# Forward Legendre products as 64-column tiles, all spectra kept in SBUF, four weight buffers

### Which function is being tuned?

```python
def layer(x, ...):
    y = ln_ch(x, ln1_g, ln1_b)                                  # mean and variance over channels
    xf = rfft(y, axis=-1) * (2 * pi / NLON)                     # longitudes
    xf = einsum('bckm,mlk->bclm', xf, PCT_FWD)                  # latitudes: Legendre, degree l >= order m
    yf = einsum('bihw,oihw->bohw', xf[:, :, :32, :32], w_r + 1j * w_i)
    y = isht(pad(yf))                                           # inverse Legendre, inverse DFT
    y = gelu(y + conv1x1(x, skip_w, skip_b))
    z = ln_ch(y, ln2_g, ln2_b)
    z = conv1x1(gelu(conv1x1(z, fc1_w, fc1_b)), fc2_w, fc2_b)
    return gelu(y + z)

out = x + layer(group_norm(x, groups=32))
```

### What was edited?

The two channels of a pair are separated where the Legendre products are made: `latitudes` uses 64 stationary columns (one order, one of real and imaginary) and writes to one half of the PSUM partitions for even channels and the other half for odd ones. Each call streams only the terms of its order (1 to 32, 33 for the two orders of a chunk) instead of 128 columns. A sample has 128 matmuls in place of 32. Output of a sample is stored by channel in `region_s`, which now holds all 8 samples, so `spec_x` is neither written nor read; `centre` reads it with strides and with a table whose rows are in that channel order (`center_halves`). The weights have a fourth buffer; chunk 0 is now the one with real terms. The inverse table moves from a buffer of its own to `region_s`, and is loaded late. Products are laid out so that a lane holds 8 or 9 neighbouring terms; they are stored in pieces of 4 KB, by ScalarE's queue, from four buffers. For the first sample three slices of the inverse Legendre run ahead of the last chunk's product.

```diff
-    m = CHUNKS - 1 - j
-    return [(m, 0, MODES - m), (CHUNKS + j, MODES - m, CHUNKS - j)]
+    return [(j, 0, MODES - j), (MODES - 1 - j, MODES - j, j + 1)]
...
+LANES = ((0, 9), (9, 17), (17, 25), (25, TERMS))
...
                 for k in range(2):
-                    for e, (m, _, _) in enumerate(chunk_orders(2 * n + k)):
-                        at = m * 2 * TERMS
-                        ins = nc.tensor.matmul(
-                            banks(6 + n % 2, 1)[:, k * 128:(k + 1) * 128],
-                            dft_out[:, 2 * m:2 * m + 2, :].rearrange("p r c -> p (r c)"),
-                            c_leg[:, at:at + 128], start=(e == 0), stop=(e == 1))
+                    for m, t0, terms in chunk_orders(2 * n + k):
+                        for r in range(2):
+                            for e in range(2):
+                                at = (2 * k + r) * TERMS + t0
+                                table = (2 * m + e) * TERMS + t0
+                                ins = nc.tensor.matmul(
+                                    banks(6 + n % 2, 1)[64 * e:64 * e + 64, at:at + terms], dft_out[:, 2 * m + r, :],
+                                    c_leg[:, table:table + terms], start=True, stop=True)
...
-                nc.scalar.activation(x_spec[:, 2 * n:2 * n + 2, :, h, :], poles_at(n), ACT.Copy).then_inc(s_la, 1)
+                nc.scalar.activation(poles_of(s, n), poles_at(n), ACT.Copy).then_inc(s_la, 1)
...
-                    for half in range(2):
-                        store_spectra(PAIRS - 1, half)
...
+            sp.wait_ge(s_dft, B * WAVES)
+            load_weights(3)
+            for j in range(4, CHUNKS - 1):
+                load_weights(j, j - 4)
+            load_weights(CHUNKS - 1, CHUNKS - 4)
             for k in range(LOADS):
                 sp.dma_start(xb[:, k * LOAD:(k + 1) * LOAD], xv[0, :, k * LOAD:(k + 1) * LOAD]).then_inc(s_xb[k], 16)
...
-                    ins = nc.tensor.matmul(banks(6 + k, 1)[:, 0:B * TERMS], c_center[:, :], xm[e][:, k, :],
-                                           start=True, stop=True)
+                    at = (2 * j + k) * TERMS
+                    ins = nc.tensor.matmul(banks(6 + k, 1)[:, 0:B * TERMS].rearrange("p (b t) -> p b t", b=B),
+                                           c_halves[:, :], spec[:, :, at:at + TERMS], start=True, stop=True)
...
+            for j in range(CHUNKS - 1):
+                centre(j + 1)
+                product(j)
+            pe.wait_ge(s_ip, 16)
+            pe.wait_ge(s_xs, CHUNKS)
+            for i in range(3):
+                inverse_slice(0, i, True)
+            product(CHUNKS - 1)
+            inverse_slice(0, 3, True)
...
+            def store_chunk(j):
+                act.wait_ge(s_ya, j + 1)
+                act.wait_ge(s_yd, j + 1)
+                for q, (t0, t1) in enumerate(LANES):
+                    act.dma_start(spec_y[:, j, t0:t1, :].rearrange("b t o -> b (t o)"),
+                                  ys[j % 4][32 * q:32 * q + 16, 0:(t1 - t0) * C]).then_inc(s_yo[j % 4], 16)
...
+            for j in range(CHUNKS):
+                copy_product(j)
+                store_chunk(j)
+                if j == CHUNKS - 3:
+                    act.wait_ge(s_cx, CHUNKS)
+                    act.dma_start(inv_p[0:ROWS_PAD, :, :], inv_legendre).then_inc(s_ip, 16)
+                    act.wait_ge(s_pad, 1)
+                    for e in range(4):
+                        act.wait_ge(s_yo[e], 64 * (CHUNKS - 4) // 4)
+                    load_products(0, CHUNKS - 4, s_yt0)
+            for e in range(4):
+                act.wait_ge(s_yo[e], 64 * CHUNKS // 4)
+            load_products(CHUNKS - 4, CHUNKS, s_yt)
```

More of the change, by code:

```diff
@@ L30 @@
 POLES = CHUNKS // 2
+SLOT_OF = [j % 4 for j in range(CHUNKS - 1)] + [0]
 GROUPS = WAVES + POLES
+LANES = ((0, 9), (9, 17), (17, 25), (25, TERMS))
 STATS = (3, 3, 3, 3, 4)
@@ L41, in chunk_orders, with turn_of, build @@
 def chunk_orders(j):
-    m = CHUNKS - 1 - j
-    return [(m, 0, MODES - m), (CHUNKS + j, MODES - m, CHUNKS - j)]
-def build(nc, x, w_spec, dft, legendre, inv_legendre, inv_dft, ident, group_avg, center, one_sht,
+    return [(j, 0, MODES - j), (MODES - 1 - j, MODES - j, j + 1)]
+def turn_of(j):
+    return sum(SLOT_OF[n] == SLOT_OF[j] for n in range(j + 1))
+def build(nc, x, w_spec, dft, legendre, inv_legendre, inv_dft, ident, group_avg, center, center_halves, one_sht,
           skip_t, fc1_t2, fc2_pad, columns, spec_x, spec_y, out):
@@ L67, in build @@
         dft_out = region_d[:, 0:COMP * C // 2].rearrange("p (k c) -> p k c", k=COMP)
-        x_spec = region_s[:, 0:CHUNKS * 4 * TERMS].rearrange("p (j a s t) -> p j a s t", j=CHUNKS, a=2, s=2)
+        spec = region_s[:, :].rearrange("p (b w) -> p b w", b=B)
         wt = [region[:, at:at + WEIGHTS].rearrange("p (t r o) -> p t r o", t=TERMS, r=2)
-              for region, at in ((region_x, 0), (region_x, WEIGHTS), (region_u, 0))]
+              for region, at in ((region_x, 0), (region_u, 0), (region_x, WEIGHTS), (region_u, WEIGHTS))]
+        xs, ys = [], []
         at = 0
-        xm, xs, ys = [], [], []
         for s in range(2):
-            xm.append(region_s[:, at:at + 2 * B * TERMS].rearrange("p (r k) -> p r k", r=2))
-            at += 2 * B * TERMS
+            xs.append(region_d[:, at:at + TERMS * 24].rearrange("p (t k) -> p t k", k=24))
+            at += TERMS * 24
         for s in range(2):
[L79 to L82, removed]
+            ys.append(region_l[:, s * 9 * C:(s + 1) * 9 * C])
+        for s in range(2):
+            ys.append(region_d[:, at:at + 9 * C])
+            at += 9 * C
+        assert at <= COMP * C // 2
         xb = region_u[:, WEIGHTS:WEIGHTS + PIX]
@@ L109, in build @@
         c_center = sb("c_center", 128)
+        c_halves = sb("c_halves", 128)
         c_dft = sb("c_dft", COMP)
@@ L176, in build @@
         s_oneb = sem("s_oneb")
-        s_xo = sem("s_xo")
-        s_wl = [sem(f"s_wl{s}") for s in range(3)]
-        s_xm = [sem(f"s_xm{s}") for s in range(2)]
+        s_wl = [sem(f"s_wl{s}") for s in range(4)]
         s_xs = sem("s_xs")
@@ L183, in build @@
         s_yd = sem("s_yd")
-        s_yo = [sem(f"s_yo{s}") for s in range(2)]
+        s_yo = [sem(f"s_yo{s}") for s in range(4)]
         s_f1s = sem("s_f1s")
@@ L253, in load_sample @@
                                  xv[s, :, k * LOAD:(k + 1) * LOAD]).then_inc(s_xl[h][k], 16)
[L255 to L263, removed]
             for tile, src in first_loads:
@@ L273, in _, with load_weights @@
             with sp.Fori(1, PAIRS - 1) as p:
-                load_sample(2 * p + 2, 0, False)
-                for half in range(2):
-                    store_spectra(p - 1, half)
-                load_sample(2 * p + 3, 1, False)
-            def load_weights(j, s, mixed):
-                if mixed is not None:
[L282 to L297, removed]
+                for h in range(2):
+                    load_sample(2 * p + 2 + h, h, False)
+            def load_weights(j, mixed=None):
+                if mixed is not None:
+                    sp.wait_ge(s_mix, mixed + 1)
+                sp.dma_start(wt[SLOT_OF[j]], w_spec[j, :, :, :, :]).then_inc(s_wl[SLOT_OF[j]], 16)
             def load_products(b, j0, j1, done):
@@ L302, in load_products @@
                                  spec_y[b + B * r, j0:j1, :, :].rearrange("j t o -> t j o")).then_inc(done, 16)
-            sp.dma_start(inv_p[0:ROWS_PAD, :, :], inv_legendre).then_inc(s_ip, 16)
-            for half in range(2):
-                store_spectra(PAIRS - 2, half)
             sp.wait_ge(s_tr, (B - 1) * BATCHES)
-            load_weights(0, 0, None)
+            sp.dma_start(wt[0][:, 0:MODES, 0, :], w_spec[0, :, 0:MODES, 0, :]).then_inc(s_wl[0], 16)
+            sp.dma_start(wt[0][:, MODES, :, :], w_spec[0, :, MODES, :, :]).then_inc(s_wl[0], 16)
@@ L310, in _ @@
             sp.wait_ge(s_dft, (B - 1) * WAVES)
-            load_weights(2, 2, None)
+            load_weights(1)
             sp.wait_ge(s_tr, B * BATCHES)
-            load_weights(1, 1, None)
-            for half in range(2):
-                store_spectra(PAIRS - 1, half)
-            sp.wait_ge(s_xo, 128 * PAIRS + 128)
-            for j in range(2):
-                load_spectra(j, j, True)
+            load_weights(2)
+            sp.wait_ge(s_dft, B * WAVES)
+            load_weights(3)
@@ L521, in _, with product @@
                 .then_inc(s_f1c, 1)
-            def product(j, e, slot, loaded, first, real=0):
-                pe.wait_ge(s_wl[slot], 16 * loaded)
+            def product(j):
+                e, slot, real = j % 2, SLOT_OF[j], MODES if j == 0 else 0
+                pe.wait_ge(s_wl[slot], 16 * turn_of(j) + (16 if slot == 0 else 0))
                 pe.wait_ge(s_xs, j + 1)
-                if not first:
+                if j >= 2:
                     pe.wait_ge(s_ya, j - 1)
                     pe.wait_ge(s_yd, j - 1)
-                for blk in range((TERMS + 3) // 4):
```

(136 more changed lines are left out.)

38 lines of the change are left out of this document (18 added, 20 removed).

### What does the profiler show before the change?

The page is one execution under the profiler, slowest core; times in us unless marked ns, Lnnn a source line. Parts: engine busy times, 40 slices in busy tenths (PEclk is TensorE's granted clock), DMA queues, the critical chain, the costliest instruction groups (busy, mean ns, idle before and its releaser), DMA issues.

```text
span 1003.4 us, 19530 instructions
## 1 busy us (share of the span) xinstructions
PE 845.0 (84%) x7254; PEld 615.9 (61%) x7254; DVE 579.5 (58%) x1158; ACT 499.4 (50%) x1098; POOL 330.9 (33%) x198
## 2 busy tenths in 40 slices
PE   1499999999955656556799999999999999999994
PEld 1499999999944544445556555565555655556551
DVE  5888777884113322333656666666666666666553
ACT  0789888989711211122135444454444544445563
POOL 2323332133000000000025445454454544545665
PEclk9699999999977977777999999999999999999996
DMA  9534636829959699999204443344433444333432
GB/s 372 200 127 142 197 125 152 191 56 187 376 156 405 246 408 403 406 393 295 50 1 139 157 146 128 146 138 156 143 129 146 138 156 144 129 146 118 155 126 105
DMA packets 63898, 188.90 MB, mean 188 GB/s; under 512 B 21270, under 2 KB 43286, under 8 KB 53526
## 3 DMA queue, kind: packets, MB, share of 16 engines
q1 hardware_dynamic: 63862, 188.42, 53.7%
HBM read 146.20 MB, written 42.21 MB: 188 GB/s over the span
## 4 chain that ended last, share of the span: by engine, by line
issue 35%; PE 18%; POOL 16%; ACT 12%; DMA 10%; DVE 6%; SPq 2%; POOLq 0%; ACTq 0%; DVEq 0%
POOL region_x L410 14%; DMA region_s<-spec_x 9%; ACT region_u L700 6%; PE ps L481 5%; ACT region_d L708 5%; PE ps L537 4%; PE ps L443 3%; PE ps L464 2%; DVE gn_st L839 2%; PE ps L549 2%; POOL l_r L402 2%; SPq L295 1%; DVE region_l L963 1%; PE ps L590 1%; DVE ln_st L873 1%
## 5 line engine op out<-in xcount | busy, mean ns | idle before, releaser
L402 POOL TENSOR_TENSOR l_r<-l_w,minus_half 128x8 f32<-128x8 f32 x64 | 105.5, 1648 | 499.1 <-DVE l_w L1007 499.0
L700 ACT ACTIVATE region_u<-ps,ln_r 128x128 f32<-128x128 f32 x512 | 168.1, 495 | 11.0 <-DVE ln_r L887 11.0
L776 ACT ACTIVATE region_x<-l_r 128x512 f32<-128x512 f32 x64 | 40.2, 629 | 242.9 <-POOL l_r L402 242.9
L410 POOL TENSOR_TENSOR region_x<-region_x,region_u 128x1024 f32<-128x1024 f32 x64 | 151.3, 2364 | 7.7 <-ACT region_x L790 7.7
L388 POOL TENSOR_SCALAR region_x<-region_x,gn_ab 128x1024 f32<-128x1024 f32 x64 | 75.8, 1202 | 162.0 <-DVE gn_ab L866 162.0
L464 PE MATMUL ps<-c_dft,region_u 128*128 128x128 f32 x1024 | 126.3, 280 | 1.2 <-ACT region_u L700 0.9
L992 DVE TENSOR_TENSOR region_x<-ps,region_x 128x1024 f32<-128x1024 f32 x64 | 78.4, 1225 | 81.0 <-PE ps L657 81.0
L464 PEld LDWEIGHTS ps<-c_dft,region_u 128*128 128x128 f32 x1024 | 121.8, 193 | 2.8 <-ACT region_d L708 1.7
L612 PE MATMUL ps<-region_u,skip_s 128*128 128x512 f32 x256 | 120.6, 593 | 1.4 <-DVE region_u L986 1.4
L752 ACT ACTIVATE region_l<-ps 16x1152 f32<-16x1152 f32 (+1 forms) x32 | 34.2, 1068 | 158.2 <-PE ps L537 158.0
L873 DVE BATCH_NORM_STATS2 ln_st<-ps 128x6 f32<-128x256 f32 x256 | 93.2, 411 | 31.0 <-PE ps L443 30.5
(11 more groups left out here) (65 smaller groups left out, 1207.9 us busy)
## 6 DMA issues: line engine op xcount, KB each, us to landing
region_x<-in_w_spec SPq DMA_DIRECT2D x14, 4224.0 KB, 15.5
region_x<-in_x SPq DMA_DIRECT2D x32, 1024.0 KB, 4.8
region_u<-in_x SPq DMA_DIRECT2D x32, 1024.0 KB, 5.4
out_dram<-region_x SPq DMA_DIRECT2D x64, 512.0 KB, 2.9
spec_x<-region_s SPq DMA_DIRECT2D x32, 132.0 KB, 4.2
region_u<-in_w_spec SPq DMA_DIRECT2D x1, 4224.0 KB, 14.8
region_s<-spec_x SPq DMA_DIRECT2D x16, 264.0 KB, 11.6
region_d<-spec_y SPq DMA_DIRECT2D x14, 264.0 KB
```

Of the source, the lines that this page charges most:

```text
L402: nc.gpsimd.tensor_tensor(l2_r[i % 2][:, :], l2_w[i % 2][:, :], minus_half[:, :], ALU.pow)\
L410: nc.gpsimd.tensor_tensor(ob[i % 2], r2[i % 2], xb[:, k * STEP:(k + 1) * STEP], ALU.add)\
L700: ins = nc.scalar.activation(u[h][:, :, k * BATCH + t], banks(2 * (k % REGIONS), 2)[:, t * 128:(t + 1) * 128], ACT.Copy, scale=ln_r[k % RE ...
```

### What were the times without the change?

| | before |
|---|---|
| median of 3 runs | 1006.65 us |
| profiled execution's own time, span | 1005.19 us, 1003.4 us |
| PE busy, of the span | 845.0 us, 84% |
| ACT busy | 499.4 us, 50% |
| DMA, whole span | 188.90 MB, mean 188 GB/s |
| DMA between 360 and 400 us | share 1.01, 406 GB/s |
| chain of waits from 260 to 500 us, by line | transfers `region_s<-spec_x` 36.9%, product (L537) 16.8%, centre (L549) 6.9% |

### What happened to the run time?

Slower: a run takes 3.3% more time than it did.

The changed kernel takes 1038.17 us (median of 4 runs, 1037.30 to 1042.31), the kernel before, measured beside it, 1006.89 us: ratio 1.0327, 95% interval 1.0300 to 1.0354. That is 31 us more, where 20 us less was forecast.

The account below looks back on a forecast made before the run. Stage two was taken as bound by transfers, with stage one's Legendre products on TensorE in the chain; 1006.6 - 28 (stage two) + 8 (stage one) = 987 us, range 973 to 1020 us.

Parts of the forecast that it names:

- 28 us off stage two: Stage two: without spectra reads and their store and queue trips, stage three starts at about 466 us, against 494.5 us.
- 8 us onto stage one: Stage one: 256 Legendre records a sample instead of 64 cost 1 us more a sample, 8 us in all.
- the loads set the pace: Stage one's Legendre products: weight loads with both halves overlapped give some 33 ns a record, 8.4 us a sample.
- loads that don't overlap: Stage one rival: about 55 ns a record, stage one gains 53 us, kernel near 1031 us; chance of slower 0.24.
- transfers end 28 us sooner: Stage two: last weights land near 437 us; product, store, read back, inverse slice and turns reach stage three at about 466 us.
- the sum of the bytes: Stage two: twelve chunks of weights, their stores and the inverse table are 57 MB, at 406 GB/s 141 us.
- Stage three did not change: Stage three: claimed to be unchanged, with no term in the sum.
- Reading spectra from SBUF: Stage two: a chunk moves about 4.6 MB instead of 4.9 MB; store, read and two queue round trips before the first vanish.

### Why was the prediction wrong?

The forecast was 987 us: 28 us off stage two and 8 us onto stage one. Measured: 1038.17 us, with stage one 31 us longer and stage two unchanged. Both terms of the sum missed.

**The main cause.** The Legendre products as 64-column tiles cost about 36 us, by a lower clock of TensorE and by waits for instructions. With them alone put back to 128 columns the changed kernel took 1002.22 us, 0.5% less than the kernel before (1007.29 us beside it); the channels of a pair are then not separated, but the later stages do the same work. With the tiles alone put into the kernel before, it took 1044.28 us.

**The step that said: the loads set the pace, some 33 ns a record, 8.4 us a sample.** The pace was right at full clock: the first 64 records of a sample took 2.04 us, 32 ns each, with both column halves overlapped. What failed was taking this pace for the whole product. The forecast used no price for the clock and none for code. The kernel before had a sign of the first: its products of stage two took 31 ns a record at a clock of 1.00 (132 in 4.05 us), the row that the forecast used, but also 39 ns at a mean clock of 0.77 (135 in 5.21 us).

- *The granted clock.* It fell from 1.00 to 0.50 while TensorE ran these records without a gap, each streaming 1 to 32 columns, and the 16 transposes that follow took 3.2 us and more instead of 2.0 us. At 0.50 a record took 56 ns (87 in 4.88 us). Over stage one the mean clock was 0.89, against 1.00 before. With 64 columns streamed in each record, mostly surplus, it was 0.99, stage one ended 9.6 us earlier (307.2 against 316.8 us) and the kernel took 1024.74 us. The Trainium skill, "TensorE: Matmul & The Clock Gate", Part 1, says that the half clock is the default and that activity releases it. Here the clock fell although the profile has TensorE busy for 1.98 of 2.00 us in a stretch at 0.60.
- *The code.* A sample has 256 Legendre records instead of 64. In two of the loop's three turns TensorE stopped at the end, and in all three with the 64 columns; the packets of instructions rose from 23 to 58 in the whole kernel (34 with the 128-column products in the changed kernel), and from 1 to 9 in one turn of the loop. With the loop written out, on top of the 64 columns, stage one ended another 11 us earlier (296.1 us) and the kernel took 1014.62 us. The nine stops of more than 0.4 us in the changed kernel's Legendre products, transposes and stage-two products all ended 1.3 to 1.7 us after a packet of instructions had landed, so they are waits for code: the timing shows it, though no run changes the fetches alone. The Trainium skill, "Runtime: NRT & Kernel Launch", Instruction fetch mechanics, says that a taken branch beyond the part of the code held on the chip stalls until it is fetched; the gain from the written-out loop agrees. The same section of the Trainium skill calls the crossing from one 16 KiB block to the next mostly hidden. Here it was not always: in written-out code of short records single stops of 1.26 and 2.96 us remained.
- *The rest.* From 296.1 us to the 286.9 us of the old form are 9 us: about 0.7 us a sample by the slower pace (30.8 against 30.1 us where nothing stopped), near 5 us in all where 8 us were forecast, and the stops that remain (4.5 us).

The two shares depend on this order. The stops grew where the clock was held (up to 0.81 and 1.28 us in the changed kernel, up to 1.85 and 2.80 us with the 64 columns), and no run writes the loop out with the short columns left as they are.

**The rival in the prediction: loads that don't overlap, 55 ns a record, 1031 us.** Its time was near, and its mechanism was not what happened: at full clock a record never took 55 ns, even with 64 columns streamed. The half clock made the 56 ns.

**The step that said: transfers end 28 us sooner and stage three starts right behind them.** The first half held. The last weights were forecast near 437 us from a stage one ending at 286 us, 151 us behind it. They were issued at 436.2 us and landed 26.5 us later, at 462.7 us, 146 us behind the last Legendre product. The second half failed. From these weights to stage three the forecast had 29 us, and it took 64.6 us, of which the last product waited 37.8 us, to 500.5 us. The program puts three inverse slices ahead of this product, and they need the read of the first 12 chunks, for which the forecast had no term. This read was issued at 453.0 us and released TensorE at 485.1 us, as it shared the DMA engines with the last weights, the inverse table (1.5 MB, 24.9 us) and 4.2 MB of x. After the idle time the slices ran at half clock, 3.8 us each instead of 2.0 us. With x loaded later the kernel took 1029.50 us, and with the product also ahead of the slices 1016.09 us, which brings stage two to 186 us from 210 us, of 180 us that were forecast. The inverse table was in the sum of the bytes, but not in the order of the waits.

**What held.** Stage three did not change (508.0 against 508.9 us). Reading spectra from SBUF brought the first chunk closer: 8.0 us from the last Legendre product to the first product, against 15.0 us. A chunk took about 10.9 us (seven from 375.4 to 451.9 us) where it took 12.2 us (six from 394.7 to 468.1 us). These gains were spent in the wait for the read.

### What carries over to other kernels?

Cutting a matmul into tiles that stream few columns lowers the arithmetic but multiplies the records; before doing it in a chain on TensorE, price the records at half clock too (56 ns against 32 ns here) and count what the code in the loop grows by. Where the form is needed, try streaming surplus columns: here nearly four times the columns cost 2% in a record and gave 13 us back by the clock. A gain in the middle arrives only if the step behind it can start: look at what the next instruction in program order waits for, and at what else was handed to the DMA engines just before it.

### What did the runs show of the hardware?

- Two 64-column halves overlap in float32: 32 ns a record with 1 to 32 columns (64 in 2.04 us), 33 ns with 64 columns (64 in 2.08 us), at a granted clock of 1.00. Nearly four times the columns cost 2%.
- The granted clock fell to 0.50 during uninterrupted short matmuls (0.89 on average over stage one). The same number of matmuls with 64 columns kept it at 1.00, but for a short fall behind stops (0.99 on average).
- A turn of TensorE's loop with about 520 matmul records and as many weight loads fetched 1 packet of instructions and had no stop; with about 900 of each it fetched 9. The stops there were up to 1.85 us and 2.80 us in one turn, and the second kind vanished with the loop written out.
- A stop of TensorE that the profile puts down to nothing, or to an engine that had long been done, ended 1.3 to 1.7 us after a packet of instructions had landed.
- In the written-out products of stage two, which take 31 ns a record, TensorE stopped in four chunks in a row, each time 9 records earlier in the chunk, that is after 127 matmul records more (123 of products, 4 of `centre`):

```profile
334.95 2.16 PE L493 MATMUL ps<-region_x,region_d 128*16 128x128 f32 x72
338.21 2.14 PE L493 MATMUL ps<-region_x,region_d 128*16 128x128 f32 x60 [1.10 <-issue]
...
341.37 1.93 PE L493 MATMUL ps<-region_u,region_d 128*16 128x128 f32 x63
344.77 2.36 PE L493 MATMUL ps<-region_u,region_d 128*16 128x128 f32 x69 [1.47 <-issue]
```

With a weight load beside each matmul this is a stop every 254 records. It probably cost little here, as the chunks behind them waited 2.56 us and more for their weights.
